# W1 as the stationary operand of the hidden layer, and a new order of TensorE's products in each step

### What does this kernel compute?

```python
h = relu(layernorm(x));   deg = adj.sum(-1)
x = x + relu(concat([h, (adj @ h) / max(deg, 1e-6)]) @ W.T)
H = (adj != 0);  w = adj[:, 0, :]                      # incidence, weights of hyperedges
A = H @ diag(1 / H.sum(0)) @ H.T;   Dn = 1 / (H @ w)   # 0 where the sum is 0
h = relu(layernorm(x))
g = relu(Dn * (A @ (h @ W1.T)) + b1)                   # 512 hidden features
q = (layernorm(g) * gamma + beta) @ W2.T
x = x + h + Dn * (A @ q) + b2
```

### Which lines change?

The hidden layer takes W1 as the stationary operand and leaves g transposed (hidden features on partitions), so that the transposes go. Dn is now a factor along the free dimension: it is stored to DRAM, spread over the partitions by a DMA, and multiplied into uT by VectorE ahead of the split into halves; b1 becomes a bias of the ReLU on ScalarE. The row sums of g are no longer a sum along an engine's row: two constant columns of W2_hi give the mean of g, GpSimd adds up the squares of four hidden blocks, and two small products in the next step give the mean of squares. The banks of PSUM are dealt out anew: the second half of g lies in the bank of the second half of q. A and QV run for b+2, and the order in a step is uT, mean of squares, R, half of QV, the hidden layer, A, the other half of QV, y, W2. There are four buffers for adj instead of two, and the fill and the drain are written anew to match.

```diff
-        ps_q = [bank[7], bank[6]]
+        ps_q = [bank[6], bank[5]]
+        def ps_g(g):
+            if isinstance(g.round, int) and g.off == B - 2:
+                return [chunks(bank[0]), chunks(bank[3])]
+            return [chunks(bank[i]) for i in ((1, 2) if g.last else (0, 5))]
...
 # GpSimd
+            def sum_squares(g):
+                pool.wait_ge(squares_ready, g.count(NC))
+                pool.tensor_tensor(pair_sum[:, :, :], squares[:, 0:2, :], squares[:, 2:4, :],
+                                   ALU.add).then_inc(pair_sum_ready, 1)
+                pool.wait_ge(pair_sum_ready, g.count(1))
+                pool.tensor_tensor(square_sum[:, :], pair_sum[:, 0, :], pair_sum[:, 1, :],
+                                   ALU.add).then_inc(square_sum_ready, 1)
...
             def step(b):
+                rstd_1(far); rstd_3(done); adj_low(ahead); q_low(done)
+                norm2(first); x1_b2(first); h2_low(first)
+                sum_squares(b); y_part(first); w_low(far)
...
 # ScalarE
+            def relu_g(g, h):
+                act.wait_ge(w1out_ready, g.count(NC, h + 1))
+                for j in range(2):
+                    i = act.activation(ps_g(g)[h][:, j, :], ps_g(g)[h][:, j, :], ACT.Relu,
+                                       bias=b1_s[:, 2 * h + j:2 * h + j + 1])
+                i.then_inc(relu_ready, 1)
+            def gT_high(g, h):
+                act.wait_ge(relu_ready, g.count(NC, h + 1))
+                act.activation(gT_hi[:, 2 * h:2 * h + 2, :], ps_g(g)[h], ACT.Copy).then_inc(gT_hi_ready, 1)
+            def squares_3(g, h):
+                act.wait_ge(gT_lo_ready, g.count(NC, h + 1))
+                act.activation(squares[:, 2 * h:2 * h + 2, :], ps_g(g)[h], ACT.Square,
+                               bias=neg_shift[:, 0:1]).then_inc(squares_ready, 1)
...
             def step(b):
+                shift_squares(done); hT_high(ahead); B_low(ahead); uT_high(b)
+                adj_high(ahead); q_high(done, 0); q_high(done, 1)
+                V_high(ahead, 0); Q_copy(ahead, 0)
+                relu_g(b, 0); gT_high(b, 0); relu_g(b, 1)
+                A_high(ahead, 0); gT_high(b, 1); A_high(ahead, 1)
+                squares_3(b, 0); h_2(first); h2_high(first); squares_3(b, 1)
+                V_high(ahead, 1); Q_copy(ahead, 1); Be_high(far); B_high(far)
...
 # VectorE
-            def conv1(g_, c):
-                dve.scalar_tensor_tensor(out=g[:, c, :], in0=ps_w1(g_)[c][:, :], scalar=Dn[g_.slot4][:, c:c + 1],
-                                         in1=b1_bc[:, :], op0=ALU.mult, op1=ALU.add).then_inc(conv1_ready, 1)
+            def scale_uT(g):
+                dve.wait_ge(uT_ready, g.count(1))
+                dve.tensor_tensor(ps_uT(g)[:, :, :], ps_uT(g)[:, :, :],
+                                  dn_bc[g.slot][:, :].unsqueeze(1).to_broadcast([P, NC, N]),
+                                  ALU.mult).then_inc(uT_scaled, 1)
...
             def step(b):
+                stats_1(next_); Be_low(ahead); hT_low(ahead); scale_uT(b); aggr_1(next_)
+                var_3(done); degree(first, 0); uT_low(b); degree(first, 1); deg_rec(first)
+                aggregate(first); final_q(done, 0); final_q(done, 1)
+                residual(first); stats_2(first); V_low(ahead, 0); aggr_2(first)
+                gT_low(b, 0); A_low(ahead, 0); gT_low(b, 1); A_low(ahead, 1); D_rec(ahead)
+                H_T(far); count_1(far); D_n(ahead); centre_xT(far); B_e(far)
+                final_y(done); V_low(ahead, 1)
...
 # TensorE
             def hidden(g):
-                    product(ps_w1(g)[c], three(
-                        lambda f: uT_hi[:, f, part(c)], lambda f: uT_lo[:, f, part(c)],
-                        lambda f: W1_hi[:, f, :], lambda f: W1_lo[:, f, :])).then_inc(w1out_ready, 1)
+                for h in range(2):
+                    if h == 1 and g.plus(-1).exists and not late(g):
+                        pe.wait_ge(qf_ready, g.plus(-1).count(NC))
+                    for j in range(2):
+                        o = 2 * h + j
+                        i = product(ps_g(g)[h][:, j, :], three(
+                            lambda f: W1_hi[:, f, part(o)], lambda f: W1_lo[:, f, part(o)],
+                            lambda f: uT_hi[:, f, :], lambda f: uT_lo[:, f, :]))
+                    i.then_inc(w1out_ready, 1)
...
             def q_raw(g, c):
                 if c == 0:
-                    if g.plus(1).exists:
-                        pe.wait_ge(A_lo_ready, g.plus(1).count(NC))
+                    elif not late(g):
+                        pe.wait_ge(squares_ready, g.count(NC))
...
             def step(b):
-                uT(b); R(first); A(first, 0); hidden(b); A(first, 1); y_out(done)
-                g_transposed(b, 0); g_transposed(b, 1); QV(ahead); q_raw(b, 0); q_raw(b, 1)
+                uT(b); square_mean(done); R(first); QV(ahead, 0); hidden(b)
+                A(ahead); QV(ahead, 1); y_out(done); q_raw(b, 0); q_raw(b, 1)
```

More of the change, by code:

```diff
@@ L74, in gnn_two_layers_kernel @@
     mean_rows = [nc.dram_tensor(f"mean_rows{i}", [N], F32, kind="Internal").ap() for i in range(2)]
+    dn_rows = [nc.dram_tensor(f"dn_rows{i}", [N], F32, kind="Internal").ap() for i in range(2)]
     with ExitStack() as ctx:
@@ L259, in step @@
             def step(b):
-                done, far, next_ = b.plus(-1), b.plus(3), b.plus(4)
+                done, first, ahead, next_, after = b.plus(-1), b.plus(1), b.plus(2), b.plus(4), b.plus(5)
                 if next_.exists:
[L262 to L266, removed]
+                    load_xT(next_)
+                    load_adj(next_)
+                    store_means(next_)
+                if first.exists:
+                    spread_dn(first)
+                if after.exists:
+                    load_x(after)
+                if ahead.exists:
+                    store_dn(ahead)
+                if next_.exists:
+                    spread_means(next_)
                 if done.exists:
                     store_y(done)
-                if next_.exists:
-                    store_means(next_)
             def fill():
@@ L339, in wab_low, with w2_centre @@
                                    ALU.subtract).then_inc(wab_ready, 1)
-            def w2_centre(o):
-                pool.tensor_tensor(W2c[:, o, :], W2g[:, o, :], w2_mean[:, :], ALU.subtract).then_inc(w2_centred, 1)
+            def w2_centre():
+                pool.wait_ge(w2_mean_ready, 1)
+                pool.wait_ge(w2g_ready, 1)
+                for o in range(HC):
+                    i = pool.tensor_tensor(W2c[:, o, :], W2g[:, o, :], w2_mean[:, :], ALU.subtract)
+                i.then_inc(w2_centred, 1)
             def w2_low():
@@ L412, in step @@
             def step(b):
                 done, first, ahead, far = b.plus(-1), b.plus(1), b.plus(2), b.plus(3)
+                if far.exists:
+                    rstd_1(far)
+                if done.exists:
+                    rstd_3(done)
+                if ahead.exists:
+                    adj_low(ahead)
                 if done.exists:
                     q_low(done)
[L416 to L419, removed]
@@ L420, in step @@
                 if first.exists:
                     norm2(first)
-                if first.exists and done.exists:
+                    x1_b2(first)
                     h2_low(first)
[L424 to L427, removed]
+                sum_squares(b)
                 if first.exists:
                     y_part(first)
+                if far.exists:
+                    w_low(far)
             def fill():
@@ L470, in drain @@
                 rstd_last(1)
-            run(pool, step, [fill, lambda: step(g0)], drain)
+            run(pool, step, [fill], drain)
         @block.scalar
@@ L557, in h2_high @@
                 act.activation(h2_hi[:, :, :], h2[:, :, :], ACT.Copy).then_inc(h2_hi_ready, 1)
-            def squares_3(g_):
-                act.wait_ge(nmean3_ready, g_.count(1))
-                for c in range(NC):
-                    i = act.activation(squares[:, c, :], g[:, c, :], ACT.Square, scale=HID ** -0.5,
-                                       bias=nmean3[:, c:c + 1], accum_out=var3[:, c:c + 1])
-                i.then_inc(var3_ready, 1)
             def Be_high(g):
@@ L585, in step @@
             def step(b):
-                done, first, ahead = b.plus(-1), b.plus(1), b.plus(2)
-                if b.exists:
-                    uT_high(b)
-                if first.exists and done.exists:
-                    B_low(first)
+                done, first, ahead, far = b.plus(-1), b.plus(1), b.plus(2), b.plus(3)
+                if done.exists:
+                    shift_squares(done)
+                if ahead.exists:
+                    hT_high(ahead)
+                    B_low(ahead)
+                uT_high(b)
+                if ahead.exists:
+                    adj_high(ahead)
                 if done.exists:
@@ L593, in step @@
                         q_high(done, c)
```

(282 more changed lines are left out.)

477 lines of the change are left out of this document (255 added, 222 removed).

### What did one profiled run look like?

How to read it: one execution, slowest core, us unless ns; L and a number is a source line. 1 busy time by engine, 2 the same in 40 slices (tenths; PEclk the granted TensorE clock), 3 DMA queues, 4 the chain that set the end, 5 groups by cost and what they waited for, 6 DMA issues and landing times.

```text
span 494.3 us, 10978 instructions
## 1 busy us (share of the span) xinstructions
PE 481.2 (97%) x3264; PEld 443.6 (90%) x3264; DVE 426.1 (86%) x1326; ACT 382.0 (77%) x992; POOL 323.1 (65%) x506
## 2 busy tenths in 40 slices
PE   6989999999999999999999999999999999999986
PEld 5778999999999999999999999999999999999975
DVE  4787889888889988888988888898888899888875
ACT  2677787788878778888777887877888787788762
POOL 3685666676666677666667666666766667777533
PEclk9899999999999999999999999999999999999999
DMA  8342554535454445344354445534444536532001
GB/s 268 114 76 28 95 94 77 75 69 88 82 90 79 91 68 73 76 92 93 78 76 76 80 86 87 85 82 73 74 85 80 91 89 83 68 63 43 23 23 42
DMA packets 48725, 39.75 MB, mean 80 GB/s; under 512 B 10816, under 2 KB 48064, under 8 KB 48704
## 3 DMA queue, kind: packets, MB, share of 16 engines
q1 hardware_dynamic: 48704, 39.50, 43.7%
HBM read 31.07 MB, written 8.42 MB: 80 GB/s over the span
## 4 chain that ended last, share of the span: by engine, by line
PE 90%; DVE 3%; POOL 2%; ACT 2%; issue 1%; DMA 1%; SPq 0%; DVEq 0%; POOLq 0%; ACTq 0%
PE bank L1048 79%; PE bank L1147 5%; PE bank L1113 3%; PE bank L1107 3%; DMA WabT_raw<-WabT 1%; POOL W_lo L347 1%; POOL W2c L342 1%; DVE hT_lo L726 0%; ACT h L551 0%; ACT W2g L490 0%; DVE g L706 0%; ACT g L535 0%; DVE h_lo L691 0%; DVE gT_lo L691 0%; POOL y L405 0%
## 5 line engine op out<-in xcount | busy, mean ns | idle before, releaser
L377 POOL TENSOR_TENSOR h_lo<-h,h_hi 128x512 fp32r<-128x512 f32 x29 | 37.6, 1296 | 70.9 <-ACT h_hi L557 70.9
L1048 PE MATMUL bank<-W_hi,gT_hi 128*128 128x256 f32 x256 | 72.5, 283 | 1.1 <-DVE gT_lo L691 1.0
L1048 PE MATMUL bank<-W_lo,gT_hi 128*128 128x256 f32 x256 | 72.4, 283 | 0.0
L1048 PE MATMUL bank<-W_hi,gT_lo 128*128 128x256 f32 x256 | 72.4, 283 | 0.0
L535 ACT ACTIVATE g<-g 128x512 f32<-128x512 f32 x64 | 40.5, 632 | 23.5 <-DVE g L706 20.7
L519 ACT ACTIVATE gT_hi<-bank 128x512 fp32r<-128x512 f32 x64 | 38.4, 601 | 25.7 <-PE bank L1147 25.7
L1048 PE MATMUL bank<-Wab_hi,hT_hi 128*128 128x512 f32 x128 | 53.6, 419 | 2.6 <-DVE hT_lo L726 2.6
L706 DVE SCALAR_TENSOR_TENSOR g<-bank,Dn,b_bc 128x512 f32<-128x512 f32 x64 | 48.1, 751 | 6.1 <-PE bank L1048 3.3
L691 DVE TENSOR_TENSOR uT_lo<-bank,uT_hi 128x512 fp32r<-128x512 f32 x32 | 22.1, 691 | 35.2 <-ACT uT_hi L523 35.2
L1048 PEld LDWEIGHTS bank<-W_hi,gT_hi 128*128 128x128 f32 x256 | 49.0, 191 | 3.2 <-issue 1.9
L1048 PE MATMUL bank<-Wab_lo,hT_hi 128*128 128x512 f32 x128 | 51.2, 400 | 0.0
(11 more groups left out here) (133 smaller groups left out, 1759.5 us busy)
## 6 DMA issues: line engine op xcount, KB each, us to landing
x_s<-x SPq DMA_DIRECT2D x32, 256.0 KB
xT_s<-xT SPq DMA_DIRECT2D x32, 256.0 KB
adjT_s<-adjT SPq DMA_DIRECT2D x32, 256.0 KB
out<-y SPq DMA_DIRECT2D x31, 256.0 KB, 2.2
mean_bc<-mean_rows SPq DMA_DIRECT2D x29, 128.0 KB, 4.9
WabT_raw<-WabT SPq DMA_DIRECT2D x2, 256.0 KB, 5.3
W2T_raw<-W2T SPq DMA_DIRECT2D x1, 512.0 KB, 5.5
W1T_raw<-W1T SPq DMA_DIRECT2D x1, 512.0 KB, 6.4
```

Of the source, the lines that this page charges most:

```text
L377: pool.tensor_tensor(h2_lo[:, :, :], h2[:, :, :], h2_hi[:, :, :].bitcast(F32), ALU.subtract).then_inc(h2_lo_ready, 1)
L1048: i = pe.matmul(out_[:, 0:rhs.shape[-1]], lhsT, rhs, start=n == 0, stop=n == len(pairs) - 1)
```

### What were the times without the change?

| | |
|---|---|
| time, median of 3 runs | 496.75 us (495.53 to 496.88) |
| profiled execution, its time and span | 496.4 us, 494.3 us |
| TensorE products busy | 481.2 us (97%) |
| VectorE busy | 426.1 us (86%) |
| ScalarE busy | 382.0 us (77%) |
| GpSimd busy | 323.1 us (65%) |
| granted TensorE clock, mean | 0.996 |

### Faster or slower?

The edit cost 63.1% of the run time.

The kernel after takes 808.63 us (median of 4 runs, 805.06 to 812.04) against 496.14 us for the kernel before in the same session: a ratio of 1.6305, 95% interval 1.6219 to 1.6391. The change costs 312.5 us. 510 us was predicted.

What follows compares the result with a forecast made beforehand. It took a ring through W2's wait for the second squares to bound the loop: 15.1 us per graph against 14.53, adding 17 us over 30 graphs, less 1.7 us in fill and drain; 512, taken as 510 us, range 492 to 520.

Steps and rivals of the forecast that it cites:

- the wait that was forecast to cost time: Ahead of W2, on the second half of the squares: TensorE was to idle there about 1 us per graph.
- the sum: Ring of one graph from uT through scaling, q, hidden layer, squares, h2 and W2 to the next uT: 15.1 us.
- a few waits differ: Closing remark on the whole run beside fill and drain losing 1.7 us of transposes; no size of its own.
- TensorE bounds the loop: In the loop of the kernel before, TensorE's work was the chain that ended last, 14.53 us per graph.
- W2 waits for both halves of the squares: At W2 on TensorE: its second output shares g's second-half bank, so W2 starts late; a graph takes 15.1 us.
- The passes: ScalarE's passes in a graph: seven or eight of 256 columns, 2.8 us, and four of 512, 2.2 us.
- By TensorE's work alone 14.0 us: Loop on TensorE: transposes' 0.87 us go, two small products add 0.3 us; if this sets the step, about 481 us.

### Why was the prediction wrong?

The direction came out right by luck: the wait that was forecast to cost time cost 0.1 us a graph at most, and something else made the kernel slower. The size was off by a factor of more than 20: plus 13 us forecast, plus 312 us measured.

- **The main cause was left out of the sum.** The change sends each graph's Dn to DRAM in 256 pieces of 4 bytes and spreads it back. The kernel before already stored its means so, once per graph; the change made it two such stores per graph on one DMA queue. In the kernel after, the queue moves some 3 GB/s for about 10 us after the store of Dn, and what is issued behind it lands late: the store of y after 11.5 us (median) in place of 2.2 us, the loads of xT and adj after 11.7 and 12.4 us. With Dn's way through DRAM taken out and nothing else changed, the kernel took 513.0 us, so 295.6 of the 312.5 us, 95%, are this. Why the pieces hold up the queue stays open. The forecast put all transfers into "a few waits differ".
- **That a late store could close a ring was not seen.** With two buffers for y, GpSimd may not fill one before that buffer's last store has landed, and the rest of GpSimd's list stands behind that wait: the scale of a layer norm, for which VectorE's q waits, and for that TensorE's hidden layer, from which the next y comes. It is a ring of 24.9 us per graph, of which the store is 11.9 us. Four buffers alone brought the time from 808.6 to 642.5 us. Without the stores of Dn the same four buffers were worth only 5.3 us (513.0 to 507.7): the ring hurts because of the slow store, not because y stands next to last on TensorE. In the kernel before, only issuing the store of y behind that of the means made 736.2 us out of 494.4 us.
- **"TensorE bounds the loop" held before and fails after.** TensorE is 66% busy in place of 97%. Without Dn's trip and with four buffers for y it bounds the loop again, busy for 298.8 us of 300 us.
- **"W2 waits for both halves of the squares" was a misreading.** The wait stands ahead of W2's second half only. In the run without Dn's trip and with four buffers, W2 began 1.39 us before the second squares ended and lost 0.1 us at most; a graph took 14.50 us, not the 15.1 us of the sum. The passes were not the fault: from the end of uT to the end of the second squares the sum has 10.8 us, and that run took 11.5 us. That run's 507.7 us lies near the 510 us forecast by accident: its span is 12.6 us longer than before the change, 3.0 us of it before the first graph's uT is split into halves, 7.3 us over the 31 graphs that follow and 2.3 us after the last. The 7.3 us lie in the fill: the first two of these graphs take 37.7 us in place of 30.0 us (TensorE is busy for 23.1 us of the stretch from 30 to 60 us, against 28.7 us), and the other 29 are no slower than before. What sets these was not tried.
- **"By TensorE's work alone 14.0 us" was mis-sized.** The two small products for the mean of squares take 0.58 to 0.61 us, not 0.3 us, and from the start of the product ahead of them to that of the second product behind them they add 0.7 to 0.9 us to the pitch of the others. W2 with two more columns takes 256.59 - 253.61 = 2.98 us, where twenty-four products at 0.12 us were put at 2.9 us. Together they give back the 0.87 us of the transposes: 14.50 us against 14.53 us before. Even with Dn's trip and the ring out of the way, the loop gained nothing.

### What carries over to other kernels?

Price a new trip through DRAM by its pieces and by what stands behind it in the queue, not by its bytes: here a trip that stores 1 KB per graph in 4-byte pieces cost 295.6 us in all. Before adding one, list what is issued behind it, who waits for that, and whether the wait closes a ring through a buffer that is used again. And read a wait's place in the code to the indentation: the first half of W2 covered, to 0.1 us, a wait that the forecast put ahead of all of it.

### What did the runs show of the hardware?

A store of 1 KB in 4-byte pieces held up a store of 256 KB behind it on its queue. The Trainium skill, on the page "DMA: Bandwidth & Descriptors", section "Two DMAs through the same engine are not ordered", says that the descriptors in one queue of an engine start in order; the traces fit that, with y landing in 11.88 us when issued 1.7 us behind the store of Dn, and in 2.1 us (median) when that store is gone. In the kernel before with y issued 0.56 us behind the store of the means, y landed in 10.61 us, though 0.26 MB, as much as y, had moved within 2.3 us; there an order of starts alone does not explain the landing, and its cause stays open.

TensorE's clock made the waits dearer. The kernel after by stretches (us, busy time of each engine, granted clock, DMA share, GB/s):

```profile
401.00:406.00 5.00, 5.00 (x39) 4.74 (x38) 3.69 (x12) 2.34 (x5) 0.53 (x1) 1.00 0.06 4
407.00:411.00 4.00, 0.00 (x0) 0.00 (x0) 0.00 (x0) 0.00 (x0) 0.00 (x0) 1.00 0.43 151
412.00:417.00 5.00, 1.30 (x6) 1.30 (x7) 2.20 (x6) 1.71 (x5) 4.76 (x9) 0.50 0.09 26
```

TensorE does nothing from 407 to 411 us, and when it resumes, the granted clock is 0.50, the level of 1.2 GHz. The twelve products of the hidden layer's second half then take 2.93 us, where twelve of 256 columns took 1.42 us at the full clock: 1.5 us more, in this turn of the ring as in the one before (2.94 us at 390.79 us).
